# Graph attention on one core: only the last pair goes bank by bank, the sums move between two masks, and row transfers move behind adjacency loads

### What is the reference?

```python
# N = 6144 nodes, 512 features, 8 heads of 64; adj is (6144, 6144) int32 of 0 and 1
h_in = maximum(layernorm(x), 0)
h = einsum('ni,hif->hnf', h_in, W)
s1 = einsum('hnf,hf->hn', h, a1); s2 = einsum('hnf,hf->hn', h, a2)
scores = leaky_relu(s1[:, :, None] + s2[:, None, :], 0.2)
scores = where(adj[None] > 0, scores, -9e15)
att = softmax(scores, -1)
out = einsum('hnm,hmf->hnf', att, h)          # per head, N x 64
return x + elu(out.transpose(1, 0, 2).reshape(N, 512))
```

### What was edited?

The bank-by-bank end of a step shrinks from two pairs to one. The sums of the step before are taken after the mask of pair 2 and before that of pair 3, instead of after the complement tile of pairs 0 and 1. The store of a block's rows is issued after the first two adjacency loads of the following step instead of before them, and the load of the next block's x after that step's last adjacency load instead of after its third.

```diff
@@ -729,9 +729,10 @@
         DVE_CMP = (4, 6, 10, 12, 16, 18, 22)
         ACT_N = 2 * NU - len(DVE_CMP)
         FIRST = 2
-        LAST = 2
+        LAST = 1
         assert FIRST + LAST <= RING
         EXP_AT = 14
+        SUMS_AT = 2
         TP = BT // 2
 
         def dve_count(k):
@@ -894,7 +895,7 @@
                 dve.wait_ge(tile_moved, 16 * (s + 2))
                 mask_chunk(adj_in[:, c % 2, :], c).then_inc(mask_ready, 1)
 
-            FINISH = {0: take_sums, 4: add_halves, 6: invert, 8: normalise, 16: elu_below, 18: elu, 22: add_residual}
+            FINISH = {4: add_halves, 6: invert, 8: normalise, 16: elu_below, 18: elu, 22: add_residual}
             MASK_AT = {8: (0,), 10: (1,), 12: (2,), 14: (3,), 18: (4,), 20: (5,)}
 
             def step(s, masks, moved, before):
@@ -903,6 +904,8 @@
                 dve.wait_ge(tile_moved, 16 * (moved + 1))
                 for k in range(0, NU, 2):
                     make_b(s, k)
+                    if before and k == SUMS_AT:
+                        take_sums(s)
                     make_b(s, k + 1)
                     if k + 2 in DVE_CMP:
                         compare(s, k + 2)
@@ -934,6 +937,7 @@
             step(MASKED, False, MASKED, True)
             with dve.Fori(MOVED, NS) as s:
                 step(s, False, MOVED, True)
+            take_sums(NS)
             for finish in FINISH.values():
                 finish(NS)
 
@@ -1024,10 +1028,10 @@
                 for c in range(NAC):
                     if s < MASKED:
                         load_adjacency(s, c)
-                    if c == 2 and s % H == 1 and s > H:
-                        load_rows(s // H)
-                if s % H == 0 and s > 0:
-                    store_rows(s // H - 1)
+                    if c == 1 and s % H == 1 and s > H:
+                        store_rows(s // H - 1)
+                if s % H == 1 and s > H:
+                    load_rows(s // H)
             store_rows(NB - 1)
 
             pool.wait_ge(res_stored, 16 * (BT // 2) * NB)
```

### What does the profiler show before the change?

One profiled execution on the slowest core, in us unless ns is written; L12 is line 12 of the kernel. 1 busy time (PEld: TensorE's weight loads), 2 busy tenths in 40 slices (PEclk: granted clock), 3 DMA queues, 4 the chain that ended last, 5 costly groups with the idle time before them and its releaser, 6 DMA issues.

```text
span 2659.0 us, 94232 instructions
## 1 busy us (share of the span) xinstructions
PE 2422.3 (91%) x38226; PEld 2307.5 (87%) x38226; DVE 2313.5 (87%) x3383; ACT 2228.6 (84%) x2221; POOL 210.0 (8%) x342
## 2 busy tenths in 40 slices
PE   7999007999999999999999989999989999999997
PEld 4555007999999999999999989999989999999997
DVE  4343897999998999998999979999989999888986
ACT  3332449899999899999999979999989999999995
POOL 1222001000001000001000001000010000000000
PEclk9999558999999999999999989999999999999998
DMA  5556479565668656568565676656576564333222
GB/s 164 188 178 199 154 239 202 160 180 160 173 167 223 176 156 182 160 168 229 173 170 172 177 156 197 177 166 179 156 210 169 172 177 126 114 114 90 82 82 65
DMA packets 389931, 437.41 MB, mean 165 GB/s; under 512 B 164720, under 2 KB 337136, under 8 KB 389616
## 3 DMA queue, kind: packets, MB, share of 16 engines
q1 hardware_dynamic: 349008, 284.53, 41.1%
q0 software_dynamic: 40608, 147.87, 17.0%
HBM read 356.25 MB, written 38.34 MB: 148 GB/s over the span
## 4 chain that ended last, share of the span: by engine, by line
PE 69%; DVE 10%; issue 6%; DVEq 2%; DMA 1%; SPq 1%; ACT 0%; POOL 0%; ACTq 0%
PE psum L955 69%; DVE arena L823 2%; DVE scratch L849 2%; DVE arena L802 1%; DVE scratch L637 1%; DVE scratch L643 1%; DVE arena L817 1%; SPq L194 1%; DVE scratch L842 1%; DMA adj_bytes<-in_adj 1%; DVE adj_bytes L643 0%; DVEq L842 0%; DVEq L802 0%; DMA scratch<-parts_dram 0%; DMA arena<-s1t_dram 0%
## 5 line engine op out<-in xcount | busy, mean ns | idle before, releaser
L771 ACT ACTIVATE arena<-arena,neg_s 128x1024 int8 (+1 forms) x1968 | 2053.4, 1138 | 23.6 <-DMA arena<-s1t_dram 12.0
L955 PE MATMUL psum<-arena 128*128 128x130 f16 x24576 | 1477.2, 220 | 48.0 <-DVE arena L823 29.1
L955 PEld LDWEIGHTS psum<-arena 128*128 128x128 fp8e5 x24576 | 1450.2, 97 | 56.1 <-issue 56.1
L817 DVE SCALAR_TENSOR_TENSOR arena<-arena,pattern 128x512 int32<-128x512 int32 x1152 | 829.5, 746 | 133.1 <-PE psum L955 126.0
L955 PE MATMUL psum<-scratch,arena 128*128 128x130 f16 x12288 | 728.3, 219 | 7.4 <-DMA scratch<-parts_dram 7.4
L955 PEld LDWEIGHTS psum<-scratch,arena 128*128 128x128 fp8e5 x12288 | 716.5, 97 | 7.7 <-DMA scratch<-parts_dram 7.7
L823 DVE SCALAR_TENSOR_TENSOR arena<-arena 128x1024 int32<-128x1024 int32 x576 | 702.2, 1219 | 0.0
L802 DVE TENSOR_SCALAR arena<-arena,neg_s 128x1024 uint8 (+1 forms) x336 | 252.2, 750 | 0.0
L1007 POOL DMA_DIRECT2D adj_bytes<-in_adj x234 | 123.7, 529 | 1615.9 <-DVE mask L190 1604.8
L190 DVE TENSOR_SCALAR mask<-adj_bytes 128x1024 uint8<-128x1024 int32 x285 | 194.8, 691 | 24.6 <-DMA adj_bytes<-in_adj 15.1
L965 PE MATMUL psum<-em,tiny 128*128 128x130 bf16 x384 | 84.1, 219 | 136.6 <-DVE arena L823 136.6
(11 more groups left out here) (79 smaller groups left out, 608.7 us busy)
## 6 DMA issues: line engine op xcount, KB each, us to landing
adj_bytes<-in_adj POOLq DMA_DIRECT2D x234, 512.0 KB, 4.5
arena<-parts_dram SPq DMA_DIRECT2D x192, 520.0 KB, 3.8
scratch<-parts_dram SPq DMA_DIRECT2D x96, 520.0 KB, 4.9
adj_bytes<-in_adj SPq DMA_DIRECT2D x51, 512.0 KB, 4.3
arena<-s1t_dram SPq DMA_DIRECT2D x48, 512.0 KB, 6.0
parts_dram<-scratch SPq DMA_DIRECT2D x16, 1040.0 KB, 4.9
scratch<-in_x SPq DMA_DIRECT2D x24, 512.0 KB, 5.3
scratch<-in_x POOLq DMA_DIRECT2D x24, 512.0 KB, 7.6
```

The lines of the kernel that those rows point to most:

```text
L771: nc.scalar.activation(cmps[:, k % CRING, :, e], s1b[:, bass.ds(s & 1, 1), :].rearrange("p a n -> p (a n)"), ACT.Sign, bias=neg_s2[:, 2 * ...
L817: nc.vector.scalar_tensor_tensor(out=b32[:, k % RING, :], in0=cmp32[:, k % CRING, :], scalar=pattern32[:, bass.ds(k * H + (s & (H - 1)), 1 ...
L955: last = nc.tensor.matmul(bank[t][:, which * HALF:(which + 1) * HALF], of[:, k % RING, t * P:(t + 1) * P, e], parts_ring[k // CH % SLOTS][ ...
```

### How fast was the old version?

| what | value |
|---|---|
| time, median of 3 runs (lowest, highest) | 2653.45 us (2641.6, 2655.29) |
| the profiled execution: its time, its span | 2660.89 us, 2659.0 us |
| TensorE busy | 2422.3 us, 91% of the span |
| VectorE busy | 2313.5 us, 87% |
| ScalarE busy | 2228.6 us, 84% |
| TensorE share of the chain that ended last | 69% |
| one mask b of a pair (line 817) | 746 ns mean, 1152 times |
| one complement tile c of two pairs (line 823) | 1219 ns mean, 576 times |
| sums of two banks: scale (842), add (849) | 424 ns and 417 ns mean, 192 times each |

### What happened to the run time?

Run time stayed within half a per cent, up by 0.42%.

The changed kernel takes 2656.03 us (median of 20 runs, 2643.79 to 2670.28), the kernel before in the same comparison 2648.99 us (20 runs, 2635.7 to 2662.16). The ratio is 1.0042, 95% interval 1.0026 to 1.0058: slower by about 11 us, 7 to 15 us by the interval (the two medians alone lie 7 us apart).

What follows compares the result with a forecast made beforehand. Between row stores TensorE was taken as the limit, with larger losses around the row transfers. From 2653.5 us, 5 (step boundary), 11 (late x) and 6 (gaps) came off, giving 2632 us, range 2612 to 2650.

Steps and rivals of the forecast that it cites:

- the two chunks ahead of the store would relieve it: Steps that begin a block: issuing two adjacency loads well before the store gives back about 6 of 18.9 us of gaps.
- the meeting of store and transposes: Steps that begin a block: the store still meets the transpose, so only about 6 of the 18.9 us come back.
- the gaps were TensorE's program held up by transfers: TensorE's gaps with no wait shown, 18.9 us in three places, read as its instructions held up by transfers.
- x behind all six chunks would save four mask waits: Later in block-beginning steps: x after all six adjacency loads removes VectorE's chunk wait and four TensorE waits, 11 us.
- the step boundary would gain between 0 and 0.2 us a step: Ordinary step boundaries: the new order of masks and sums gains 0 to 0.2 us each, about 5 us over 47.
- The new wait for the first bank sum: At a step boundary: one more mask ahead of the sums makes TensorE wait about 0.35 us for freed banks.
- the old one of 0.39 us: Before pair 2 at a step boundary: TensorE's 0.39 us wait for the late complement tile nearly goes.
- The way to the slower side that was named: Every step's first bank delayed 0.7 us by the extra mask, 33 us over 47, ending at 2675 us; slower: chance 0.09.

### Why was the prediction wrong?

The prediction was 2632 us, 21 us below the 2653 us known then; measured side by side, the kernel before takes 2649 us and the changed one 2656 us, a ratio of 1.0042.

**The main cause.** The store of a block's 2 MB of output was moved behind two adjacency loads of 512 KB (chunks). With the store alone put back, the ratio to the kernel before went from 1.0042 to 0.9947: the store's new place costs 0.95%, about 25 us. With the store behind the first chunk only it was 0.9947 as well, so the second chunk is what counts. It is issued 2.6 us before SyncE starts to issue the transposes of the mask, and is still moving then: in the next 2 us it takes 424 to 440 KB, and SyncE's queue gets 273 to 298 KB instead of 453 to 576. That queue first has loads of parts and score terms to move and the transposes behind them, so the transposes' packets begin 3.1 to 3.3 us in instead of 2.3 to 2.8. When the store's first packet begins, 2069 to 2576 of their 3072 packets are left in the four steps; in the kernel before it was 573, 1060, 1704 and 2740. While the two overlap little moves: in one such step 103 to 165 GB/s, where the kernel before had 213 to 375 in the same stretch. TensorE's program pages and its parts come late in that time: in the four steps it lost 21.1 us to pages and 3.3 us to parts in the profiled execution, and in each of them its granted clock fell to 1.2 GHz for 3.4 us or more.

That the second chunk's place costs the time is shown by timed runs. How the 25 us divide is not: the single profiled executions have 18.9 us of waits for pages before the change, 21.1 after it, 19.5 with the store put back, 11.5 with it behind the first chunk and none with it some 20 us later. The meeting is not new either. Among the profiled kernels, more than half of the transposes' packets were left in all 8 such steps with two chunks ahead of the store, and in 9 of the 20 with none or one ahead; TensorE waited 3.8 to 12.8 us for pages and parts in those 17 steps and 0 to 3.5 us in the other 11.

**That the two chunks ahead of the store would relieve it: the step that failed.** The prediction held that output and chunks going out together cost TensorE 18.9 us of gaps, and that sending two chunks well before the store gives 6 of them back. The sign was wrong: the store's new place cost 25 us. The second chunk went out only 3.1 us before the store. The chunks that stood behind the store had harmed nothing; holding the second back until the store had landed gave 0.9899 (0.9823 to 0.9975), no worse than letting it follow at once. Put ahead, the second chunk took time in which SyncE's loads and transposes had had the DMA engines to themselves. The prediction did name the meeting of store and transposes, but only as what would remain of the gaps, the same or smaller than before. The two are issued 0.48 us apart in both orders; what differs, and was not looked at, is what is still in flight at that moment.

**That the gaps were TensorE's program held up by transfers: right.** They stand at instruction counts 221 or 222 modulo 256, as program pages of one size (16,384 bytes) would space them, in the middle of pairs, where the program has no wait, and each ends 1.3 to 1.6 us after a page of program has landed. With the store some 20 us later, past the transposes, no such gap was left.

**That x behind all six chunks would save four mask waits, 11 us: right.** VectorE's wait for chunks fell from 14.6 to 0.6 us, no wait for x took its place, and in the kernel before with the new order of rows alone TensorE's wait for the complement tile fell from 24.5 to 13.3 us. With the new step boundary in both, the kernel with the late x and the old place of the store has a ratio of 0.9947 and that with x in its old place 0.9989: the move is worth 0.42%, 11 us, give or take 8.

**That the step boundary would gain between 0 and 0.2 us a step, 5 us in all: right in kind, under half the size.** The new wait for the first bank sum is 0.30 us (0.35 predicted), the old one of 0.39 us is gone; a step with masks gains 0.02 us and one without 0.18 us, about 2 us in all. This part alone measured 0.9989 (0.9966 to 1.0012), too small to tell from nothing by time alone.

**The sum.** Predicted were 5 + 11 + 6 us off. Measured by the experiments are 2 + 11 us off and 25 us on, 12 us on; the timed ratio gives 11. The way to the slower side that was named, 0.7 us at each boundary, is not what happened.

### What carries over to other kernels?

A transfer's place in its queue decides not only when it lands, but what it meets: before moving a large one, list what the other queues start within its time and what is in flight at that moment. Look for the tightest consumer, which here was no data at all but the unrolled program of the busiest engine. And judge such a change by medians of many runs: the profiled pair here showed the opposite sign, because the collision's length varies from run to run by about as much as the effect: the four block steps, in which a block begins and transposes run, add up to 223.5 us in the profiled execution before and 213.9 in that of after.

### What did the runs show of the hardware?

- A 2 MB store that overlaps DMA transposes slows both. In step 17 of the changed kernel 103 to 165 GB/s moved in all, at a DMA share of 1.15 to 1.32; with one chunk instead of two ahead of the store it was 307 and 323 GB/s in the like stretches, and 951 of the transposes' 3072 packets were left when the store began instead of 2576. In that step of the changed kernel the transposes landed after 26.5 us, against a median of 9.8 over all its steps, and the store's pieces of 512 KB after 20.3 us (median), against 7.3 with the store some 20 us later. A store of the same size in step 41, where no transposes and no adjacency loads run, left the step at 45.27 us.
- The issue of SyncE's transposes took 13.6 us beside GpSimd's store and a chunk (an adjacency load of 512 KB), and 6.4 us in an ordinary step. The Trainium skill, DMA: Bandwidth & Descriptors, section Issuing engines are not separate DMA queues, says that transfers of all issuers end up on the same 16 DMA engines and interleave. The trace agrees in that the two slowed each other.
- Late program pages can hold TensorE up for as long as 12.8 us (the longest gap, with the new row order alone), though pages are 0.8% of the DMA engines' time. TensorE went on 1.3 to 1.6 us after the page had landed.
- At the end of its stop of 5.4 us in step 17 TensorE's granted clock fell to 1.2 GHz for 3.4 us in the trace's clock records. The step was 8.6 us longer than an ordinary one and 6.8 of that were stops; 3.4 us at half the clock would make about 1.7 us of the rest, an estimate. So a stop costs more than its length.
